# A vision tower with an attention encoder and a grouped expert layer: the expert loop begins while the last image is not yet routed, with its weights loaded during the last attention pass

## What was changed

The expert stage is no longer a block of its own: its constants, semaphores and buffers are made within the attention stage, its instructions follow the last pass in the same block, and it lies in buffers that are dead by then (an arena holds the qkv weights and the q and k buffers first, the experts' weights afterwards; tiles, silu and hidden buffers lie in those of the attention). SP issues the weights in the last pass in four pairs, each after what it overwrites is dead. A first list of nine tiles is made from the counts of the first six images, which fill them for certain, within the last heads' work; the first two tiles are loaded, transposed and split in the last pass. The loop starts right after the last pass. Image 6 is routed to its end in tile 0 of the loop, and image 7 with the class tokens in tiles 1 to 5, by pieces set among the tile's own instructions on each engine; the list of the other eleven tiles follows tile 5. ACT loads its function table for the logarithm and exponential twice within the loop, and that for silu again after each.

```diff
+ARENA = {"qkv": 0, "cb": 24576, "rq": 41024, "rk": 49248, "qs": 57472, "kh": 65696, "kl": 73920, "vs": 82144, "kr16": 90336, "end": 98560}
...
+FIRST_TILES = -(-((LAST - 1) * IMG - E_G * (P - 1)) // P)
+NEXT_TILES = SLOT_TILES - FIRST_TILES
+class Experts:
...
+    def __init__(self, nc, io, keep, sb, sem, bank, e_rows, o_rows, p_flat):
+        self.nc, self.io, self.r, self.bank = nc, io, keep["route"], bank
+        self.ident, self.hout, self.hcls = keep["ident"], keep["hout"], keep["hcls"]
+        self.side = bank[7]
+        self.we = in_arena(keep["arena"], 0, [E_N, E_CHUNKS, 2 * SPLIT])
...
+        self.xs = [e_rows[:, i * ROW:(i + 1) * ROW] for i in range(2)] + [o_rows[:, i * ROW:(i + 1) * ROW] for i in range(2)]
+        self.xt = o_rows[:, 1032:1544].bitcast(F16).rearrange("p (b t k s) -> p b t k s", b=2, t=2, k=KC)
+        self.ys = o_rows[:, 1544:2056].rearrange("p (b d) -> p b d", b=2)
+        hidden = 4 * 2 * QT * S
+        free = p_flat[:, hidden:hidden + 6144]
+        self.gs = free[:, 0:2048].bitcast(F32).rearrange("p (k f) -> p k f", k=E_K)
+        self.hf = free[:, 2048:4096].bitcast(F32).rearrange("p (k f) -> p k f", k=E_K)
+        self.hid = free[:, 4096:6144].rearrange("p (k t f) -> p k t f", k=E_K, t=2)
...
+    def rows_bank(self, j):
+        return self.bank[j if j < 2 else 5][:, 0:D]
...
+    def load_weights(self, sp, a, b):
+        for e in range(a, b):
+            sp.dma_start(self.we[:, e, :, :], self.io["we_split"][e * E_CHUNKS:(e + 1) * E_CHUNKS].rearrange("j p t c -> p j (t c)")).then_inc(self.we_in, 16)
+    def wait_first_list(self, sp):
+        sp.wait_ge(self.first_ok, 1)
+        sp.wait_ge(self.r.scattered, 32 * (LAST - 1))
+    def load_tile(self, sp, j):
+        at = sp.value_load(self.tile[0:1, j:j + 1], min_val=0, max_val=XS_TILES - 1)
+        sp.dma_start(self.xs[j % XB], self.io["xs"].rearrange("(j p) c -> j p c", p=P)[bass.ds(at, 1)].rearrange("o p c -> (o p) c")).then_inc(self.xs_in[j % XB], 16)
+    def sync(self, sp):
+        for j in range(XB, SLOT_TILES):
+            sp.wait_ge(self.y_ok, j - XB + 1)
+            if j == FIRST_TILES:
+                sp.wait_ge(self.next_ok, 1)
+                sp.wait_ge(self.r.scattered, self.r.done(LAST, 32) - 16)
+            self.load_tile(sp, j)
...
+    def gpsimd(self, pool):
+        route_scatter(pool, self.r, self.io, LAST - 1)
+        for j in range(SLOT_TILES):
+            if j == 5:
+                route_scatter(pool, self.r, self.io, LAST)
+            pool.wait_ge(self.place_ok, j + 1)
+            pool.wait_ge(self.y_ok, j + 1)
+            pool.indirect_dma_start(self.io["out"].rearrange("b s d -> (b s) d"), bass.IndirectOffsetOnAxis(self.home[:, j % 2, :], 0),
...
+    def scalar(self, act, last_norm_hi):
+        r, nc = self.r, self.nc
+        nc.scalar.preload_act_table(ACT.Silu)
+        def silu(j, k):
+            act.wait_ge(self.gu_done[k], j + 1)
+            if j:
+                act.wait_ge(self.h_ok[k], j)
+            act.activation(self.gs[:, k, :], self.bank[2 * k][:, :], ACT.Silu, scale=1.0 / WS).then_inc(self.silu_ok[k], 1)
+        def inner_hi(j, k):
+            act.wait_ge(self.t_done[k], j + 1)
+            act.activation(self.hid[:, k, 0, :], self.bank[4 + k][:, :], ACT.Copy).then_inc(self.hid_hi[k], 1)
+        silu(0, 0)
+        for j in range(SLOT_TILES):
+            silu(j, 1)
+            inner_hi(j, 0)
+            if j == 4:
+                act.wait_ge(self.last_tr, 2)
+                act.activation(r.xT(LAST, 0)[:, KC * IMG:], self.side[:, 0:KC * B], ACT.Copy).then_inc(self.last_hi, 1)
+            if j + 1 < SLOT_TILES:
+                silu(j + 1, 0)
+            inner_hi(j, 1)
+            if j + 2 < SLOT_TILES:
+                self.rows_hi(act, j + 2)
+            if j == 0:
+                last_norm_hi()
+            if j == 2:
+                nc.scalar.preload_act_table_set("natural_log_exp_and_others")
+                route_rstd(act, r, LAST)
+                nc.scalar.preload_act_table(ACT.Silu)
+            if j == 3:
+                act.wait_ge(self.last_tr, 1)
+                act.activation(r.xT(LAST, 0)[:, 0:KC * IMG], self.side[:, :], ACT.Copy).then_inc(self.last_hi, 1)
+            if j == 4:
+                nc.scalar.preload_act_table_set("natural_log_exp_and_others")
+                route_exp(act, r, LAST, self.side)
+                nc.scalar.preload_act_table(ACT.Silu)
...
+    def first_list(self, v, k):
+        r, n = self.r, FIRST_TILES
+        v.wait_ge(r.dve, r.steps)
+        caps = self.steps[:, CAP + SLOT_TILES + E_G:]
+        if k == 0:
+            v.wait_ge(self.steps_in, 16)
+            r.step(v, v.scalar_tensor_tensor(self.count[:, :], r.base[:, :], float(1 - P), caps, ALU.add, ALU.subtract), False)
...
+    def next_list(self, v):
+        r, a, n = self.r, FIRST_TILES, NEXT_TILES
+        caps = self.steps[:, CAP + SLOT_TILES + E_G:]
+        wait = lambda: v.wait_ge(r.dve, r.steps)
+        wait()
+        v.wait_ge(self.first_ok, 1)
+        r.step(v, v.tensor_tensor(self.count[:, :], r.base[:, :], caps, ALU.subtract), False)
+        r.step(v, v.tensor_copy(self.left[:, 0:1], self.used[:, 1:2]), False)
+        r.step(v, v.tensor_tensor(self.left[:, 1:], self.used[:, 2:], self.used[:, 1:E_G], ALU.subtract), False)
...
+        def add_image():
+            v.wait_ge(self.last_res, 1)
+            r.rows_here(v, LAST)
+            y = rest[:, 0:QT, REST:ROW]
+            v.tensor_tensor(y, self.side[:, :].rearrange("p (j d) -> p j d", j=QT), y, ALU.add).then_inc(self.last_add, 1)
+            v.wait_ge(self.last_add, 1)
+            for t in range(QT):
+                r.step(v, v.bn_stats(r.stats[:, t, :], rest[:, t, REST:ROW]), False)
+        def add_class():
+            v.wait_ge(self.last_res, 2)
+            v.tensor_tensor(rest[0:B, QT, REST:ROW], self.side[0:B, 0:D], rest[0:B, QT, REST:ROW], ALU.add).then_inc(self.last_add, 1)
+            v.wait_ge(self.last_add, 2)
+            r.step(v, v.bn_stats(r.stats[0:B, QT, :], rest[0:B, QT, REST:ROW]))
+            for t, rows in enumerate((P, P, B)):
+                r.step(v, v.bn_aggr(r.mv[0:rows, t, :], r.stats[0:rows, t, :]), t == QT)
+            v.tensor_scalar(r.rstd[:, 2, :], r.mv[:, :, 1], EPS, None, ALU.add).then_inc(r.var_ok, 1)
...
+        inner(0, 0)
+        for j in range(SLOT_TILES):
+            inner(j, 1)
+            inner_lo(j, 0)
+            if j == 2:
+                add_class()
+            if j == 3:
+                for k in range(NEWTON):
+                    route_newton(v, r, LAST, k)
+                route_normalise(v, r, LAST)
+            if j == 4:
+                part_lo(1)
+            if j == 5:
+                for k in range(SLOTS):
+                    route_slots(v, r, LAST, self.side, k)
+            if j + 1 < SLOT_TILES:
+                inner(j + 1, 0)
+            if j == 0:
+                for k in range(WEIGHTS):
+                    route_weights(v, r, LAST - 1, k)
+            if j == 5:
+                for k in range(WEIGHTS):
+                    route_weights(v, r, LAST, k)
+            inner_lo(j, 1)
+            if j == 0:
+                for k in range(SLOTS):
+                    route_slots(v, r, LAST - 1, self.side, k)
+            if j == 1:
+                add_image()
+            if j + 2 < SLOT_TILES:
+                self.rows_lo(v, j + 2)
+            finish(j)
+            if j == 3:
+                part_lo(0)
+            if j == 4:
+                for k in range(CHOOSE):
+                    route_choose(v, r, LAST, k)
+            if j == 5:
+                self.next_list(v)
...
+    def transpose_rows(self, pe, j):
+        pe.wait_ge(self.xs_in[j % XB], 16 * (j // XB + 1))
+        if j >= 2:
+            pe.wait_ge(self.hid_lo[1], j - 1)
+        for k in range(KC):
+            x = pe.transpose(self.rows_bank(j)[:, k * P:(k + 1) * P], self.xs[j % XB][:, k * P:(k + 1) * P], self.ident[:, :])
+        x.then_inc(self.x_done, 1)
...
+    def start_tensor(self, pe):
+        self.of_tile = [pe.alloc_register("group_even"), pe.alloc_register("group_odd")]
+        pe.wait_ge(self.first_ok, 1)
+        for j in range(2):
+            pe.reg_mov(self.of_tile[j], self.chosen(pe, j))
+        pe.wait_ge(self.we_in, 16 * E_N)
+        self.gate_up(pe, 0, 0, self.group_of(pe, 0))
...
+        for j in range(SLOT_TILES):
+            g = self.group_of(pe, j)
+            self.gate_up(pe, j, 1, g)
+            if j == 0:
+                route_rank(pe, r, LAST - 1, self.side)
+            transpose_inner(j, 0)
+            if j == 4:
+                transpose_class()
+            if j == 5:
+                route_rank(pe, r, LAST, self.side)
+            if j + 1 < SLOT_TILES:
+                self.gate_up(pe, j + 1, 0, self.group_of(pe, j + 1))
+            if j == 1:
+                residual_image()
+            if j == 4:
+                route_logits(pe, r, LAST, self.side)
```

(166 more changed lines are left out.)

456 lines of the change are left out of this document (210 added, 246 removed).

## The program it belongs to

```python
h = tok(x)                                    # 3-level Haar transform with gates, 8 images of 256 x 256
h = concatenate([cls_tok, h], axis=1)         # 8 x 257 tokens of 256
h = h + attn(layernorm(h))                    # 4 layers, 16 heads of 64, relative positions, ffn 1024
h = h + ffn(layernorm(h))

def ffn(x):                                   # 4 groups of 2 experts, 512 wide; the best group of each token
    mv, mi = topk_normalized(sigmoid(xf @ macro_w), 1)
    uv, ui = topk_normalized(sigmoid(einsum('td,gde->tge', xf, micro_w)), 2)
    w = (macro_full[:, :, None] * micro_full).reshape(T, 8)
    h = silu(einsum('td,edf->tef', xf, gate_w)) * einsum('td,edf->tef', xf, up_w)
    return einsum('te,tef,efd->td', w, h, down_w)
```

## Baseline

| | |
|---|---|
| median of 3 runs | 2653.75 us (2649.84 to 2658.7) |
| the profiled execution: its time, its span | 2649.49 us, 2647.7 us |
| PE busy | 2226.1 us, 84% |
| DVE busy | 1844.0 us, 70% |
| ACT busy | 1611.5 us, 61% |
| POOL busy | 1188.7 us, 45% |
| mean granted clock of TensorE | 0.968 of full speed |
| DMA | 295.38 MB, mean 112 GB/s |

### Its profile

One profiled execution on the slowest core, in us unless ns is written; L12 is line 12 of the kernel. 1 busy time (PEld: TensorE's weight loads), 2 busy tenths in 40 slices (PEclk: granted clock), 3 DMA queues, 4 the chain that ended last, 5 costly groups with the idle time before them and its releaser, 6 DMA issues. The chain is left out here.

```text
span 2647.7 us, 61352 instructions
## 1 busy us (share of the span) xinstructions
PE 2226.1 (84%) x19254; PEld 1636.3 (62%) x19254; DVE 1844.0 (70%) x5666; ACT 1611.5 (61%) x5073; POOL 1188.7 (45%) x2205
## 2 busy tenths in 40 slices
PE   0159999999988999999899999999899989972998
PEld 0136666666766666667666666676666666651565
DVE  8837777777767777777677777777677777773333
ACT  2136666666666677676666777666576666661222
POOL 3025555555556555545565555545455555511011
PEclk9679999999999999999999999999999999996999
DMA  4344444445554444455544444546444444406110
GB/s 162 95 124 115 110 106 106 106 117 135 138 153 118 107 105 107 103 145 140 148 122 103 101 105 106 122 131 183 109 95 102 102 103 93 97 24 205 49 41 27
DMA packets 378062, 295.38 MB, mean 112 GB/s; under 512 B 45087, under 2 KB 350721, under 8 KB 376739
## 3 DMA queue, kind: packets, MB, share of 16 engines
q1 hardware_dynamic: 370603, 272.41, 41.5%
q10 hardware_dynamic: 4864, 12.68, 1.4%
q0 software_dynamic: 2272, 6.35, 0.7%
HBM read 137.71 MB, written 72.07 MB: 79 GB/s over the span
## 5 line engine op out<-in xcount | busy, mean ns | idle before, releaser
L1654 ACT ACTIVATE E<-E,nb 128x257 f32<-128x257 f32 x1024 | 517.3, 518 | 40.8 <-DVE nb L1837 40.2
L1837 DVE CUSTOM_DVE_ANT_0 E<-bk,cb 128x257 f32<-128x257 f32 x1024 | 390.3, 419 | 75.3 <-PE bk L1447 73.9
L1354 PE MATMUL bk<-hin,w_sb 128*128 128x257 f16 x3072 | 423.9, 275 | 11.8 <-ACT rel L1589 7.0
L1799 DVE TENSOR_TENSOR pt<-bk,pt 128x512 f16<-128x512 f32 x512 | 353.9, 691 | 77.0 <-ACT pt L1639 70.2
L1402 PE MATMUL bk<-ident,E 128*128 128x128 f32 x2048 | 324.1, 281 | 68.4 <-ACT E L1654 52.5
L1354 PEld LDWEIGHTS bk<-hin,w_sb 128*128 128x128 f16 x3072 | 298.0, 98 | 62.7 <-issue 10.3
L1402 PEld LDWEIGHTS bk<-ident,E 128*128 128x128 f32 x2048 | 220.4, 141 | 156.7 <-ACT E L1654 135.5
L1639 ACT ACTIVATE pt<-bk 128x512 f16<-128x512 f32 x512 | 311.3, 608 | 6.9 <-PE bk L1402 6.9
L1290 POOL TENSOR_SCALAR wf<-wf 128x256 f32<-128x256 f32 x216 | 93.9, 435 | 426.7 <-DMA wf<-in_w_dram 258.2
L1446 PE MATMUL bk<-kh,qs 128*128 128x257 f16 x1024 | 255.2, 275 | 10.8 <-DMA kl<-rk 10.6
L1240 POOL TENSOR_SCALAR rq<-rel 128x257 f16<-128x257 f32 x248 | 101.3, 409 | 342.3 <-ACT rel L1589 342.3
(11 more groups left out here) (303 smaller groups left out, 4474.7 us busy)
## 6 DMA issues: line engine op xcount, KB each, us to landing
qs<-rq SPq DMA_DIRECT2D x256, 128.5 KB
kh<-rk SPq DMA_DIRECT2D x256, 128.5 KB
kl<-rk SPq DMA_DIRECT2D x256, 128.5 KB
wf<-in_w_dram SPq DMA_DIRECT2D x168, 128.0 KB, 2.9
w_split_dram<-wh SPq DMA_DIRECT2D x168, 128.0 KB, 2.2
xs_dram<-in_c_blank_dram SPq DMA_DIRECT2D x24, 772.5 KB
w_sb<-w_split_dram SPq DMA_DIRECT2D x18, 1024.0 KB, 15.2
wf<-in_we_dram SPq DMA_DIRECT2D x96, 128.0 KB, 2.6
```

Of the source, the lines that this page charges most:

```text
L1354: r_ = mm(bank[4 + s % 2][:, 0:S], wcol(a, C_QKV, k, 3 * HD, chunk_at(s)), hin[:, m, k, :], start=i == 0, stop=i == 5)
L1654: act.activation(E[:, h % 2, qt, :], E[:, h % 2, qt, :], ACT.Exp, bias=nb[:, 2 * h + qt:2 * h + qt + 1], scale=-1.0, accum_out=sums[:, qt, ...
L1799: v.tensor_tensor(pt[:, h, 1, :, 0:IMG], bank[2 + h % 2][:, :].rearrange("p (k s) -> p k s", k=QT), pt[:, h, 0, :, 0:IMG], ALU.subtract).t ...
L1837: v.tensor_tensor_reduce(E[:, h % 2, qt, :], bank[qt][:, 0:S], cb[:, h, :], -SCORE, 3e38, ALU.add, ALU.min, nb[:, 2 * h + qt:2 * h + qt + ...
```

## Forecast, written ahead of the run

Serial routing and weight traffic were taken to bound the gap, and PE the loop. Terms of -58 for the gap, +5 last pass, +3 and +6 routing, +2 low clock sum to -42, giving 2612 us, range 2602 to 2628.

## Measured

New time over old: 0.9847, so faster.

| | before | after |
|---|---|---|
| median of 4 runs each, on the same chip | 2656.22 us | 2614.94 us (2610.33 to 2618.82) |
| ratio of the times, 95% interval | | 0.9847 [0.9827, 0.9866] |
| the profiled execution: its time, its span | 2649.49, 2647.7 us | 2615.31, 2613.5 us |
| mean granted clock of TensorE | 0.968 | 0.973 |
| PE busy | 2226.1 us (84%) | 2233.3 us (85%) |

What follows compares the result with a forecast made beforehand.

Steps and rivals of the forecast that it cites:

- The gap goes: Between the last pass and the expert loop: gate and up of tile 0 follow the last router product directly, -58 us.
- serial routing and weight traffic together: Between last pass and loop: image 7's routing and the weights' DMA at 252 GB/s were said to bound the 58.5 us.
- The loads fit in the last pass: Last pass: two experts load early, the rest about 45 us before its end, enough for about 35 us of transfer.
- The last pass, +5 estimated: Last pass: the first list on an already tight DVE, with transposes, copies and earlier normalisation, costs +5 us.
- +9 for routing: Loop: image 7's routing costs PE about +3 us, and long DVE pieces in tiles 0 to 5 stall PE, +6.
- +2 for a low clock: Start of the loop: the first products run at a low clock, as the first 24 did in 7.5 us, +2 us.

Runs made afterwards that it cites:

- three variants: The changed kernel with weights loaded late (2650.44 us), with routing before the loop (2633.84 us), or with rows' transposes in bank 7 from tile 8 on (2606.1 us, one execution).

## Review

### Why the prediction was right

**The gap goes.** The prediction let the stretch of 58 us between the last pass and the expert loop go, in which TensorE did almost nothing. Measured, the last pass's router products and the loop's first product were 58.6 us apart before and are 1.2 us apart after. This is the main cause of the 41.3 us by which the medians differ: the weights' transfer and the last image's routing run while TensorE has other work.

**What bounded the gap.** The prediction named serial routing and weight traffic together. The trace before shows that only one of the two held TensorE up. These are pieces of the chain of waits (start, length, what; SPq is the queue in which SyncE issues DMAs, L2037 its first instruction of the expert stage, L2047 its wait for scatters and tile list), then the end of image 7's routing: the last step of the tile list on DVE and the last scatter on POOL.

```profile
2409.33 0.36 SPq L2037
2409.74 0.43 SPq L2039
...
2440.74 0.02 SPq L2047
```

```profile
2428.63 0.31 DVE L2140 CAST tile<-tile_f 128x20 int32<-128x20 f32 x1
2429.27 0.89 POOL L403 DMA_INDIRECT xs_dram<-w_sb,route_slot  x1 [0.30 <-issue]
```

The first 13.4 us of the gap (2395.9 to 2409.3) went by before the expert stage had begun: POOL normalised the last image and scattered image 6 until 2406.2. Then SyncE issued the weights until 2440.7, and the first tile's rows, queued behind them (issued at 2441.8), landed at 2451.8. The routing of image 7 was done at 2430.2, and the wait for it lasted 0.02 us. TensorE's transposes of these rows took the last 2.7 us. So the gap is 13.4 + 31.4 + 11.1 + 2.7 = 58.6 us, and the routing of image 7 was hidden behind the weights. Here the prediction's reading of the gap was wrong: besides the weights and the load queued behind them it was the end of the pass that bounded it, and not the routing.

Routing comes to the fore once the weights are gone. With the weights alone put back behind the last pass the kernel took 2650.4 us, 35.5 us more than the changed one and only 5.9 less than the kernel before, which took 2656.4 us beside it; TensorE stood 35.0 us for the transfer. With the routing alone put back ahead of the loop it took 2633.8 us, 18.9 us more. The two would run side by side, so their prices don't add to the gain: 35.5 and 18.9 are 54.4 us, the gain is 41.3. What the start of the stage within the same block is worth by itself was not run.

The transfer moved 12.6 MB (8 x 1.5 MB) in 40 us, 315 GB/s as its mean and 348 GB/s over most of it. The Trainium skill, DMA: Bandwidth & Descriptors, Specifications, puts the share of one core of the memory's rate at about 358 GB/s. The 348 GB/s lie just under it, but 5 us of the last pass after show 369 GB/s (2375 to 2380), so here it is no strict bound. Whether another way of loading would be shorter was not run.

**The loads fit in the last pass.** The prediction said that about 45 us before the pass's end would do for all but the first two experts' weights. The second pair was issued at 2368.0, 40.6 us before the end of the router products. All were complete some 4 us before TensorE asked (DMA at 327 GB/s from 2370 to 2405 us, first product at 2409.7), so it holds with little to spare. They cost the pass nothing that can be seen: from the hidden products (the feed-forward layer's first) of one pass to those of the next it takes 69.3 us with the loads, and 70.1 with the loads moved behind the pass.

**The last pass, +5 estimated.** Up to its hidden products the last pass takes 69.3 us, and 69.8 to 70.9 in the traces of three variants that do the same work in it (one of them without the loads), against 65.3 and 66.6 in two of the kernel before: about +4. The tile list is computed on DVE within the last heads, where DVE was already busy 22 of 25 us. TensorE waited 2.07 and 1.56 us there for two steps in which DVE empties a bank; the same two waits took 0.90 and 0.64 us before. Then its clock fell: these windows of the trace after (start:end, length, busy of PE, PEld, DVE, ACT, POOL; clock, DMA share, GB/s) show DVE nearly full and PE at a third, and behind that mostly the lower of the clock's two levels, 1.2 GHz of 2.4.

```profile
2361.00:2364.00 3.00, 1.01 (x8) 0.69 (x8) 2.73 (x16) 1.68 (x6) 0.00 (x0) 1.00 0.00 0
2364.00:2370.00 6.00, 4.36 (x26) 2.68 (x27) 5.59 (x32) 3.35 (x12) 1.09 (x1) 0.54 0.12 22
```

The three variants show the same waits (2.07 us, then 1.78 to 1.86) and the same fall. Behind the hidden products 2.0 us come back (16.5 us before, 14.4 after, from there to the router's products). So the term was +2 instead of +5: that size was wrong.

**The loop, +9 for routing and +2 for a low clock.** The total of 11 is close to what was measured, 10.6 us (193.2 to 203.8 from the loop's first product to the end), but it is made otherwise, and here a step of the prediction failed. It put 9 us on pieces of routing. They cost 5.7 us: with the routing taken out of the loop the stretch from the first to the last down product falls from 184.8 to 179.1 us. It put 2 us on a low clock at the loop's start, because the 24 first products had taken 7.5 us before. The clock there is 1.00 after, the two groups of 12 take 2.76 and 2.75 us: the loop of before had been the one that paid, and some 2 us come back instead of being lost. Against that the start has new work: products for the last normalisation (0.43 us) and for the routing (0.27), and TensorE idle for 1.02 us, as the first silu comes late. On its chain stands a load of ScalarE's function table, 1.28 us between the last normalisation and that silu. The Trainium skill, ScalarE: Activation LUTs, What ACT_TABLE_LOAD costs, has 1283 ns for the load, as here, and a drain of some 1380 ns besides; in this trace silu starts 0.01 us after the load ends and the load 0.02 us after the activation ahead of it, so the measurement decides: 1.28 us is the whole. Gain and cost nearly cancel: from the first product to the first down product it is 10.4 us after and 10.8 before. At the other end 1.0 us is lost behind the last tile's first down product; its cause was not looked for.

**What the prediction didn't have.** The steady tile went from 9.26 to 9.50 us, some 4.3 us over the loop: with no routing in it the changed loop still takes 179.1 us between the down products, the loop of before 174.8. Bank 7 of PSUM (the memory that TensorE writes to, in 8 banks), which the transposes of the next tile's rows had to themselves, is given to the routing, so they share bank 5 with the transposes of the second expert's hidden values, and wait for DVE to empty it. With these transposes put in bank 7 from tile 8 on, and all else the same, the period was 9.25 to 9.27 us in the trace of one execution.

**How close the sum came, and by what luck.** In the loop three errors offset each other: the cost of the bank was missing (4.3), the low clock went the other way (the start is 0.3 shorter instead of 2 longer), and the routing was charged 9 instead of 5.7. With the 1.0 at the end that is 11 forecast against 10.6 measured. The last pass was charged 3 us too much. From a common point, the hidden products of the second-last pass, the traces give a gain of 44.9 and 46.4 us against two executions of before, where 42 was forecast; the medians give 41.3. So 2612 against 2614.9 us owes the gap to the mechanism, and its last few microseconds to errors that cancel and to the spread of the runs.

### What to carry to other kernels

When a gap holds two chains side by side, price each by undoing it alone. Undoing the longer one, the weights, cost 35.5 of the 41.3 us, so moving the routing alone is worth only some 6 us; moving the weights alone is worth some 22, and the routing 18.9 more on top. The shorter chain is worth moving only once the longer is gone. The trace of before shows which one it is: look how long the wait for each lasts (0.02 us for the routing here). Weights that belong to the next stage can be loaded over buffers that are dead, pair by pair, as soon as each is; look in the trace for how long before their first use they are there (4 us here). And look at what the moved work takes besides time: here a PSUM bank, which cost 0.24 us in a steady tile, by estimate 4.3 us over the loop, where the routing itself cost 5.7.

### What the runs showed of the hardware that was not expected

- In the last attention pass of the changed kernel a stretch of 3 us in which TensorE was busy 1.0 us at a clock of 1.00 was followed by 6 us at a mean clock of 0.54; matmuls of 257 columns took 0.42 us there instead of 0.27. All three variants with the tile list in the same place show the fall to 0.50 too. So a small delay on DVE can cost more than its own length; how much of the pass's +2 us is the clock was not separated.
- A switch of ScalarE's function table on the chain of waits took 1.28 us in all, with 0.02 us ahead of it and 0.01 behind; four more loads within the loop took 1.28 us each, with no more than 0.03 us on either side where work stood ready.
- The second-last pass's hidden products came at 2313.6 and 2325.0 us in two traces of the kernel before, and at 2312.4 to 2324.9 us in four with the new layout; from there to the end the two of before agree within 1.5 us (334.1 and 335.6). Differences of less than 10 us between two single traces are to be read from a common point on, not from the start.
